# A decoder layer on eight cores: setup rebuilt, and the two half projections of a tile issued in a row

**Profile.** One profiled execution on the slowest core, in us unless ns is written; L12 is line 12 of the kernel. 1 busy time (PEld: TensorE's weight loads), 2 busy tenths in 40 slices (PEclk: granted clock), 3 DMA queues, 4 the chain that ended last, 5 costly groups with the idle time before them and its releaser, 6 DMA issues. The chain is left out here.

```text
span 552.3 us, 11028 instructions; the slowest of 8 cores (544.4 to 552.3 us)
## 1 busy us (share of the span) xinstructions
PE 518.0 (94%) x3785; PEld 395.4 (72%) x3785; DVE 425.2 (77%) x757; ACT 390.7 (71%) x672; POOL 330.4 (60%) x423
## 2 busy tenths in 40 slices
PE   3588999999999999999999999999999899899995
PEld 2568888888888888888888888888887652233562
DVE  3947988899779788977987897898877468585444
ACT  4466979787897978789697969778884236588330
POOL 3352496888669687867977786888667302321000
PEclk9788999999999999999999999999999999799968
DMA  7799987987699798799979898995413215592000
GB/s 211 243 239 304 256 228 164 193 246 181 200 175 242 186 174 256 204 187 196 219 186 190 188 247 187 220 282 138 97 40 96 57 44 141 138 332 94 1 2 9
DMA packets 41875, 96.57 MB, mean 175 GB/s; under 512 B 5851, under 2 KB 17563, under 8 KB 40572
## 3 DMA queue, kind: packets, MB, share of 16 engines
q1 hardware_dynamic: 41820, 95.86, 68.6%
HBM read 93.94 MB, written 1.90 MB: 174 GB/s over the span
## 5 line engine op out<-in xcount | busy, mean ns | idle before, releaser
L909 PE MATMUL half_ps<-h_hi,w_hi 128*128 128x256 f32 x576 | 177.0, 307 | 13.3 <-DVE conv_acc L683 11.4
L909 PE MATMUL half_ps<-h_hi,w_lo 128*128 128x256 f32 x576 | 164.4, 285 | 0.0
L909 PE MATMUL half_ps<-h_lo,w_hi 128*128 128x256 f32 x576 | 164.3, 285 | 0.0
L909 PEld LDWEIGHTS half_ps<-h_hi,w_hi 128*128 128x128 f32 x576 | 111.2, 193 | 27.1 <-DVE conv_acc L683 14.2
L683 DVE SCALAR_TENSOR_TENSOR conv_acc<-half_ps,conv_w,conv_acc 128x255 f32<-128x255 f32 (+2 forms) x240 | 114.2, 479 | 12.5 <-ACT conv_acc L506 6.7
L909 PEld LDWEIGHTS half_ps<-h_lo,w_hi 128*128 128x128 f32 x576 | 111.6, 194 | 0.2 <-issue 0.2
L909 PEld LDWEIGHTS half_ps<-h_hi,w_lo 128*128 128x128 f32 x576 | 111.2, 193 | 0.0
L373 POOL TENSOR_TENSOR m_mat<-m_mat,acs_tok 128x512 f32<-128x512 f32 x64 | 99.3, 1554 | 13.7 <-DMA m_mat<-acs_rows 13.7
L671 DVE TENSOR_TENSOR w_lo<-w_raw,w_hi 128x1024 fp32r<-128x1024 f32 x70 | 97.9, 1399 | 11.1 <-ACT w_hi L481 11.1
L481 ACT CAST w_hi<-w_raw 128x1024 fp32r<-128x1024 f32 x72 | 74.7, 1039 | 4.3 <-DMA w_raw<-in_w_main 4.3
L506 ACT ACTIVATE conv_acc<-half_ps,conv_b,conv_w 128x256 f32<-128x256 f32 x80 | 44.1, 552 | 25.8 <-PE half_ps L909 20.9
(11 more groups left out here) (260 smaller groups left out, 915.9 us busy)
## 6 DMA issues: line engine op xcount, KB each, us to landing
w_raw<-in_w_main SPq DMA_DIRECT2D x72, 512.0 KB, 6.5
m_mat<-acs_rows SPq DMA_DIRECT2D x64, 256.0 KB, 7.7
wo_raw<-in_w_out SPq DMA_DIRECT2D x32, 512.0 KB, 8.4
off_mat<-exp_acs SPq DMA_DIRECT2D x64, 128.0 KB, 7.6
w<-in_w SPq DMA_DIRECT2D x6, 1024.0 KB, 13.6
wo_raw<-in_ctxT SPq DMA_DIRECT2D x1, 1024.0 KB, 12.3
early_space<-in_wq SPq DMA_DIRECT2D x1, 1024.0 KB, 8.4
wo<-in_wo SPq DMA_DIRECT2D x1, 1024.0 KB, 7.8
```

The source lines that it names most:

```text
L909: ins = nc.tensor.matmul(ps, w[:, p % W_RING, half, k, :], h[:, k, :], start=k == 0 and i == 0, stop=k == KD - 1 and i == 2)
```

**Starting point.**

| | before |
|---|---|
| median of 3 runs | 554.69 us (554.6 to 555.0) |
| the profiled execution's own time, its span | 554.39 us, 552.3 us |
| TensorE matmul busy | 518.0 us, 94% |
| VectorE busy | 425.2 us, 77% |
| ScalarE busy | 390.7 us, 71% |
| GpSimd busy | 330.4 us, 60% |
| DMA | 96.57 MB, mean 175 GB/s |
| idle of TensorE in 0 to 14, 14 to 28, 28 to 42, 42 to 56 us | 8.62, 6.53, 2.80, 1.21 us |
| TensorE busy in 98 to 380 us | 281.06 of 282 us |
| VectorE, ScalarE, GpSimd busy in 98 to 380 us | 244.01, 228.69, 222.94 us |

**Reference program.**

```python
h = x * jax.lax.rsqrt(jnp.mean(x * x, axis=-1, keepdims=True) + EPS) * norm_w
proj = jnp.einsum('bsd,od->bso', h, in_proj_w)
gate = proj[..., :D_INNER]                       # D_INNER = 8192
hBC = proj[..., D_INNER:D_INNER + CONV_DIM]
dt = proj[..., D_INNER + CONV_DIM:]              # 128 heads
hBC = jax.nn.silu(causal_conv(hBC, conv_w, conv_b))   # 4 taps
dt = jax.nn.softplus(dt + dt_bias)
A_full = -jnp.exp(A_log) * dt
A_cs = jnp.cumsum(A_full per chunk of 128)
M = (C B^T per group) * exp(A_cs[i] - A_cs[j]), causal
y = M @ (hid * dt) + C @ state * exp(A_cs) + Dp * hid
y = group_norm(y * jax.nn.silu(gate)) * gnorm_w
out = residual + y @ out_proj_w.T
```

**Change tried.** In the main loop TensorE issues P1 of pair k right behind P0 for k over 3 (up to slot 3 it stays where it was); the output product, the turn and `within` follow. The third half projection block of the setup goes to the bank of `y_ps`, and the banks of all later ones shift by one; from m = 7 on half m still waits for the reader of half m-3. In the setup the convolutions of B and C of the first group move into VectorE's dt chain, the low split of pair 3 goes to GpSimd, the transposes of dt and of the cumulative sum move from slot 2 to slot 3, the doubling of x moves ahead, the first decay matrices' clamps and exponentials move behind slot 4's other work in one exponential of four tiles, and the loads come in another order.

```diff
@@ banks @@
-            return half_ps[(2 * p + half) % PROJ_BANKS][:, 0:T]
+            m = 2 * p + half
+            if m == PROJ_BANKS:
+                return y_ps[:, 0:T]
+            return half_ps[(m - (m > PROJ_BANKS)) % PROJ_BANKS][:, 0:T]
...
-                q, was = divmod(2 * p + half - PROJ_BANKS, 2)
+                m = 2 * p + half
+                q, was = divmod(m - PROJ_BANKS - (m <= 2 * PROJ_BANKS), 2)
@@ splits @@
-POOL_SPLITS = (1, 2)
+POOL_SPLITS = (1, 2, 3)
...
+            pool.wait_ge(vec_step, V["den"])
             for p in POOL_SPLITS:
+                if p == POOL_SPLITS[-1]:
+                    pool.wait_ge(vec_step, V["acs"])
@@ load order @@
-            for p in range(RAW_RING):
+            for p in range(2):
                 load_w(p)
             for dst, src in ((conv_w, "conv_w"), (conv_b, "conv_b"), (d_skip, "d_skip"), (gnorm, "gnorm")):
                 sp.dma_start(dst[:], A[src]).then_inc(s_chan, 16)
+            for p in range(2, RAW_RING):
+                load_w(p)
             for dst, src in ((wk, "wk"), (ctxT, "ctxT"), (wv, "wv")):
                 sp.dma_start(dst, A[src]).then_inc(early.kv_in, 16)
+            load_w(RAW_RING)
...
@@ ScalarE: split of pair 0, clamps and exponentials @@
-            split_hi(0)
             for k in range(KD):
                 act.wait_ge(vec_step, V["hT%d" % k])
                 nc.scalar.copy(h_hi[:, k, :], hT[k]).then_inc(h_split, 1)
+            split_hi(0)
...
-                if i is not None and k > 1:
-                    for j in range(0 if k == 2 else i, i + 1):
-                        clamp(j)
-                        if k == 2 and j < EXP_TILES:
-                            exps(j, 1)
+                if k == 5:
+                    clamp(6)
+                    clamp(7)
+                elif i is not None and k > 5:
+                    clamp(i)
...
                     nc.scalar.copy(early.k_parts[:, 0, :], out_ps[1][:]).then_inc(early.k_part1, 1)
+                    for j in range(EXP_TILES):
+                        clamp(j)
+                    exps(0, EXP_TILES)
+                    clamp(4)
+                    clamp(5)
@@ VectorE: the chain @@
             step(nc.vector.tensor_tensor(dt_z, dt_e, dt_den, ALU.mult))
+            dve.wait_ge(s_chan, 4 * 16)
+            conv(0, 0, 0, TILES)
             step(nc.vector.tensor_tensor(dt_z2, dt_z, dt_z, ALU.mult))
             step(nc.vector.tensor_scalar(dt_s, dt_z2, LOG1P[-1], None, ALU.mult))
+            conv(1, 0, 1, TILES + GROUPS)
...
-                if 0 <= p < NPAIRS:
+                if 0 < p < NPAIRS:
@@ TensorE: the loop @@
             for k in range(NPAIRS + LAST):
                 g, s = divmod(k, U + 1)
-                if k == 2:
+                if k == KV_SLOT:
                     pe.wait_ge(vec_step, V["acs"])
...
                 if k < NPAIRS:
                     project(k, 0)
+                    if k > KV_SLOT:
+                        project(k, 1)
                 if s == 6 and g == GROUPS:
                     sums(g - 1)
                 if tile_at(k - 7) is not None:
                     out_proj(tile_at(k - 7))
...
                 if tile_at(k - 3) is not None:
                     transposes(tile_at(k - 3))
-                if k < NPAIRS:
+                if k <= KV_SLOT:
                     project(k, 1)
                 if tile_at(k - 4) is not None:
                     within(tile_at(k - 4))
```

More of the change, by code:

```diff
@@ L296, in _ @@
                 sp.dma_start(dst[:], A[src]).then_inc(s_chan, 16)
+            for p in range(2, RAW_RING):
+                load_w(p)
             for dst, src in ((wk, "wk"), (ctxT, "ctxT"), (wv, "wv")):
                 sp.dma_start(dst, A[src]).then_inc(early.kv_in, 16)
+            load_w(RAW_RING)
             sp.wait_ge(vec_step, V["acs"])
             sp.dma_start(acs_rows, acs).then_inc(scratch_out, 16)
[L302 to L305, removed]
             sp.wait_ge(act_step, S["eT"])
             sp.dma_start(exp_acs, eT).then_inc(scratch_out, 16)
+            sp.wait_ge(scratch_out, 32)
+            for i in range(4):
+                load_rows(i)
             load_w(RAW_RING + 1)
-            for i in range(M_RING // 2, M_RING):
+            for i in range(2):
+                load_e(i)
+            load_w(RAW_RING + 2)
+            for i in range(4, 6):
                 load_rows(i)
-            load_w(RAW_RING + 2)
-            sp.wait_ge(scratch_out, 32)
-            for i in range(OFF_RING):
+            for i in range(2, 4):
                 load_e(i)
+            for n in range(2):
+                load_w(RAW_RING + 3 + n)
+                for i in range(6 + 2 * n, 8 + 2 * n):
+                    load_rows(i)
+                for i in range(4 + 2 * n, 6 + 2 * n):
+                    load_e(i)
+            for i in range(10, M_RING):
+                load_rows(i)
             for k in range(NPAIRS + LAST):
-                if RAW_RING + 3 <= k + 7 < NPAIRS:
+                if RAW_RING + 5 <= k + 7 < NPAIRS:
                     load_w(k + 7)
@@ L326, in _ @@
                 if k == 0:
-                    sp.wait_ge(vec_step, V["start"])
+                    sp.wait_ge(vec_step, V["x_acc"])
                     load_wo(0)
@@ L577, in _ @@
                 i = tile_at(k - 1)
-                if i is not None:
-                    silu_gate(i)
-                if k == 1:
+                if k == 2:
                     act.wait_ge(vec_step, V["last"])
@@ L584, in _ @@
                     nc.scalar.activation(eT, acs[:, P:2 * P], ACT.Exp, scale=-1.0).then_inc(act_step, 1)
+                if i is not None:
+                    silu_gate(i)
                 p = k - 2
@@ L666, in _ @@
                                         ).then_inc(h_low, 1)
+            step(nc.vector.tensor_scalar(x_acc[:], x_tok, 2.0, None, ALU.mult), "x_acc", wait=False)
             def split_lo(p):
@@ L780, in _ @@
             dve.wait_ge(act_step, TT + 3)
-            step(nc.vector.tensor_scalar(dt_den, dt_e, 2.0, None, ALU.add))
+            step(nc.vector.tensor_scalar(dt_den, dt_e, 2.0, None, ALU.add), "den")
             step(nc.vector.reciprocal(dt_den, dt_den))
             step(nc.vector.tensor_tensor(dt_z, dt_e, dt_den, ALU.mult))
+            dve.wait_ge(s_chan, 4 * 16)
+            conv(0, 0, 0, TILES)
             step(nc.vector.tensor_tensor(dt_z2, dt_z, dt_z, ALU.mult))
             step(nc.vector.tensor_scalar(dt_s, dt_z2, LOG1P[-1], None, ALU.mult))
+            conv(1, 0, 1, TILES + GROUPS)
             for coef in LOG1P[-2:0:-1]:
@@ L796, in _ @@
             step(nc.vector.tensor_scalar(neg_last[:], acs[:, P - 1:P], -1.0, None, ALU.mult), "last")
-            dve.wait_ge(s_chan, 4 * 16)
             for k in range(NPAIRS + LAST):
                 g, s = divmod(k, U + 1)
-                if k == 3:
-                    dve.wait_ge(pe_step, E["dt_tr"])
-                    step(nc.vector.tensor_copy(dt_tok[:], tr_ps[:, 0:T].rearrange("p (c h) -> p c h", c=TT)))
-                if k == 2:
[L807 to L814, removed]
                 if s == 4 and g < GROUPS:
@@ L829, in _ @@
                         conv(conv_at(p), p, 0, tile_at(p))
+                if k == 2:
+                    dve.wait_ge(pe_step, E["acs_tr"])
+                    step(nc.vector.tensor_copy(acs_tok[:], out_ps[0][:, 0:T].rearrange("p (c h) -> p c h", c=TT)),
+                         "acs_tok")
+                    step(nc.vector.tensor_copy(dt_tok[:], tr_ps[:, 0:T].rearrange("p (c h) -> p c h", c=TT)))
                 i = tile_at(k - 3)
@@ L843, in _ @@
                     split_lo(k + 2)
+                if k == 3:
+                    dve.wait_ge(pe_step, E["dec_tr"])
+                    step(nc.vector.tensor_copy(dec_tok[:], y_ps[:, 0:P]), "dec_tok")
                 i = tile_at(k - 5)
@@ L932, in transposes @@
                 else:
-                    pe.wait_ge(vec_step, V["start"])
+                    pe.wait_ge(vec_step, V["dec_tok"])
                 for c in range(TT):
@@ L1014, in _ @@
                     ins.then_inc(pe_step, 1)
-                if k == KV_SLOT:
                     pe.wait_ge(early.kv_in, 3 * 16)
@@ L1036, in _ @@
                     sums(g - 1)
-                if k == 2:
+                if k == KV_SLOT:
+                    pe.wait_ge(gate_done, 1)
                     pe.wait_ge(act_step, S["eT"] - 1)
@@ L1855, in _ @@
             ins.then_inc(down_ready, 1)
-V = {"ms": 2, "xn": 4, "hT0": 5, "hT1": 6, "hT2": 7, "hT3": 8, "u": 9, "dtT": 19, "acs": 22, "last": 23,
-     "acs_tok": 24, "start": 27, "var": 32, "ln": 34}
+V = {"ms": 2, "xn": 4, "hT0": 5, "hT1": 6, "hT2": 7, "hT3": 8, "x_acc": 9, "u": 10, "den": 11, "dtT": 20, "acs": 23, "last": 24,
+     "acs_tok": 25, "dec_tok": 27, "var": 32, "ln": 34}
 S = {"eT": 7}
```

**After the run.** Slower: a run takes 10.1% more time than it did.

The changed kernel takes 609.42 us (608.4 to 611.2, four runs) against 554.64 us before: 1.1006 times as long, interval 1.0953 to 1.1059. That is 54.8 us slower, where +18 us was forecast. The profiled execution took 608.51 us; its span, on core 1, is 606.7 us.

A forecast was written before the change was run, and what follows sets the result against it. From about 50 us TensorE's issue was taken to bound every slot of the main loop. The sum was 554.7 + 25 (loop) - 6.5 (setup) = 573 us, range 560 to 583.

The forecast's parts named there:

- The mechanism: Main loop: P1 of tile k reuses the bank of P0 of tile k-1 and must wait for its convolution; net +25 us.
- the wait: Main loop, P1 behind P0: bank taken for 0.55 us, say 0.6; net +0.42 us a slot in about 59 slots.
- a credit beside it: Main loop, TensorE: two changes between fp32r and fp32 products fewer per slot, 0.09 + 0.09 = 0.18 us off a slot.
- the setup: Before the main loop: convolutions 0 and 1 earlier, exponentials and clamps later, a third split on GpSimd; counted as -6.5 us.
- the skip term: VectorE in the loop: the convolution runs only behind `within`, whose skip term comes at 204.52, three taps 204.92 to 206.43.
- the decay chain: Setup: convolutions 0 and 1 move ahead of this chain, which was taken to come 3 us later.

**Why the prediction was wrong.**

It said slower, by 18 us to 573 us; the change cost 54.8 us (554.6 to 609.4 us, 1.1006 times, interval 1.0953 to 1.1059). The mechanism was right in the main; the wait was sized too small, a credit beside it does not exist, and the setup had the wrong sign.

**Main cause: P1 of a pair is issued right behind P0, but needs the PSUM bank that P0 of the pair before wrote.** With three banks, half projection m reuses the bank of m-3, and for P1 that is the last pair's P0, which is free only when ScalarE's tap and VectorE's three taps have read it. In the old order the output product and the turn lay between P0 and P1, and when they were through the convolution was done. With that order alone changed in the old kernel the time was 603.2 us (1.0901). With a fourth bank added to that (bought by merging the two output banks, so another result), it was 554.2 us (1.0009, interval 0.9971 to 1.0047). Nothing in VectorE's or ScalarE's order differs between those two, so all of these 49 us hang on the bank.

**Step: P1 finds the bank taken for 0.55 us, say 0.6 on average, in 59 slots.** 0.55 us was exact for the plain slot (P0 through at 208.88, convolution done at 209.37, P1 at 209.42 in the changed kernel). The average and the count were not: the new order holds from pair 4 on, in 68 slots, and 67 waits were counted with the setup's. Start to start over one group of nine slots in the changed kernel, P1 comes 2.08 us behind P0 in five slots, and 2.09, 2.18, 3.10 and 2.68 us in the others, instead of the 1.53 us that P0 takes: 6.7 us a group, 0.74 a slot, in all nine. The two worst are where VectorE's slot carries a group's mean and the additions to the output. TensorE's timeline of the changed kernel at the first of them:

```profile
238.99 0.38 PE L929 MATMUL half_ps<-h_hi,w_hi 128*128 128x256 f32 x1
242.09 0.39 PE L929 MATMUL half_ps<-h_hi,w_hi 128*128 128x256 f32 x1 [1.40 <-DVE conv_acc L705]
```

and VectorE's:

```profile
237.92 0.16 DVE L774 TENSOR_SCALAR mean_sq<-y_ps 128x2 f32<-128x2 f32 x1 [3.24 <-PE y_ps L1020]
238.00 1.22 DVE L693 TENSOR_TENSOR w_lo<-w_raw,w_hi 128x1024 fp32r<-128x1024 f32 x1
239.13 0.75 DVE L753 SCALAR_TENSOR_TENSOR wo_lo<-wo_raw,gnorm,wo_hi 128x512 fp32r<-128x512 f32 x1
...
240.52 1.51 DVE L705 SCALAR_TENSOR_TENSOR conv_acc<-half_ps,conv_w,conv_acc 128x255 f32<-128x255 f32 x3
```

VectorE waits for the sums that TensorE makes late in its slot (237.39 us), then has a split and a scaled split ahead of the convolution, which begins at 240.52 instead of some 239.5; TensorE loses 3.10 - 1.53 = 1.57 us. In the old kernel the same lateness of VectorE cost 0.4 us, once a group, in this one slot that has no output product behind P0. The naming of one cause was too narrow too: I took the skip term, which waits for the slot's last product, for the whole of it. With the convolution put ahead of the skip term (order of the loop changed, three banks) the time was still 589.9 us (1.0647); VectorE's splits, its wait for the mean or its additions to the output then came ahead of the convolution, and P1 was late in five of nine slots.

**Step: two changes between fp32r and fp32 less a slot save 0.18 us.** It was read from real distances, but on one side only. The last projection matmul is indeed 0.12 instead of 0.21 us ahead of what follows, and P1 behind P0 takes 1.44 us instead of 1.61. But the two turns, with `within` instead of P1 behind them, take 0.31 us of start-to-start time instead of 0.14 in an ordinary slot. With four banks in both, so that P1 does not wait in the loop, the new order took 554.2 us and the old one 552.4 and 552.7. The credit of 0.18 us x 59 = 11 us was 0. In the changed kernel it even became a loss of some 0.06 us a slot: P1 starts behind a wait and takes 1.53 us all the same. A group's 7.2 us are 6.7 of waits and 0.5 that I put down to this.

**Step: the setup gains 6.5 us.** It cost 4 to 6. With the setup alone changed, the median of the four cores of one die, at the same granted clock (0.98), was 550.9 us against 547.2; the last tile's `within` came 3.6 us later on core 1 and 6 us by the medians of six cores. The first tile's came 2.4 us earlier, so the loss arose between the first and the ninth tile. The convolutions of pair 0 did come off the path: on core 1 TensorE idles 2.9 us between 14 and 28 us, before 5.3. But the decay chain ends at 26.3 instead of 24.8 us (1.5 us later, where I had taken 3), and behind it the rows of the decay matrices come late. In the changed kernel, by stretches (the columns are the stretch, its length, busy time of TensorE, its weight loads, VectorE, ScalarE and GpSimd, the granted clock, the DMA engines' share and GB/s):

```profile
42.00:56.00 14.00, 3.02 (x17) 2.82 (x16) 5.72 (x9) 7.15 (x10) 3.75 (x4) 0.64 0.98 229
56.00:70.00 14.00, 9.33 (x68) 8.08 (x66) 8.34 (x15) 9.09 (x13) 7.71 (x11) 0.74 1.03 329
```

and in the timelines of GpSimd,

```profile
48.95 2.05 POOL L386 TENSOR_TENSOR m_mat<-m_mat,acs_tok 128x512 f32<-128x512 f32 x2 [8.96 <-DMA m_mat<-acs_rows]
```

ScalarE

```profile
50.03 0.63 ACT L583 ACTIVATE m_mat<-m_mat 128x512 f32<-128x512 f32 x1 [6.10 <-POOL m_mat L386]
```

and TensorE:

```profile
53.72 0.58 PE L929 MATMUL half_ps<-h_hi,w_hi 128*128 128x256 f32 x1 [10.98 <-DVE conv_acc L705]
```

From 42 to 56 us TensorE is busy 3.02 of 14 us and its granted clock means 0.64 (a mean of the levels of 1.2 and 2.4 GHz; it had idled for 11.0 us), with the DMA engines full (share 0.98, then 1.03). GpSimd waits 8.96 us for rows of the decay matrices, ScalarE for GpSimd, and the tap of pair 4 stands behind those clamps in ScalarE's order. Taking two clamps out of the tap's way did not bring the time down (609.2 us in the profiled execution): the 11.0 us wait became waits of 3.8, 5.0 and 5.7 us.

Full DMA engines alone do not explain it: in the kernel before their share is 1.01 in the same 14 us on core 1, with TensorE busy 12.27 us. What differs is the order in which the loads are issued. SyncE's timeline in the kernel before, where the rows of twelve tiles are issued by 35.5 us:

```profile
26.78 3.79 SPq L277 DMA_DIRECT2D m_mat<-acs_rows  x6
...
31.95 3.57 SPq L277 DMA_DIRECT2D m_mat<-acs_rows  x6
```

and in the changed kernel, where by then there are four, and the next come in twos between loads of weights:

```profile
29.39 1.74 SPq L280 DMA_DIRECT2D m_mat<-acs_rows  x4
...
33.36 2.42 SPq L274 DMA_DIRECT2D w_raw<-in_w_main  x1
35.82 2.03 SPq L280 DMA_DIRECT2D m_mat<-acs_rows  x2
```

The two issued from 35.82 us on are those that GpSimd takes up at 48.95 us. That this order sets the stretch is what the rows suggest; no run changed it by itself, so the cause of the setup's loss stays open.

The sum, on core 1 up to the last tile's `within`: 51.9 us for the order alone, 3.6 for the setup alone, 3.2 that neither shows alone, 58.7 us. Forecast were +25 and -6.5. By the medians of the cores it is 52, 6 and 1 us; the cores of one execution differ by more than the 3.2 us, so that term shows nothing.

**What to carry to other kernels.**

Before two producers are put back to back, count which consumer frees the second one's buffer: here the distance in the ring, and not the average load of the engines, decided, and an order that looks like idle interleaving may be what gives the consumer its time. Size such a wait over the whole period, in the slots where the consumer has its odd jobs (a mean, the additions to the output), since slack that hid them is gone as well. A slot of the old kernel that already lacks what is being moved away shows the wait in small: here P1 came 0.54 instead of 0.14 us behind the turn in the one slot of a group without an output product. And where a reordering saves a transition, price the new neighbour of every instruction that moved, not only the pair that came together.

**What the runs showed of the hardware.**

The cost of going from one kind of matmul to another shows only in sums of start distances: the two fp32 turns take 0.14 us ahead of an fp32r projection and 0.31 us ahead of fp32 products, and the projection's first spacing is 0.20 us behind the turn and 0.12 behind another projection. A slot with four changes of kind and one with two last the same, 5.48 and 5.48 us. TensorE's granted clock stayed at 1.00 in the whole loop (98 to 434 us) in spite of a wait in every slot: waits of 0.5 to 1.6 us inside 6 us slots cost their own length and no clock.
